# Scaled input and layer-2 sum in PSUM, GpSimd's weight pieces in two parts, halves of an add together

**Profile.** How to read it: one execution, slowest core, us unless ns; L and a number is a source line. 1 busy time by engine, 2 the same in 40 slices (tenths; PEclk the granted TensorE clock), 3 DMA queues, 4 the chain that set the end, 5 groups by cost and what they waited for, 6 DMA issues and landing times. The chain is left out here.

```text
span 1413.6 us, 28855 instructions
## 1 busy us (share of the span) xinstructions
PE 1091.7 (77%) x8805; PEld 1028.2 (73%) x8806; DVE 723.9 (51%) x2080; ACT 557.7 (39%) x1413; POOL 349.5 (25%) x364
## 2 busy tenths in 40 slices
PE   0002669999899799989979999917797798788793
PEld 0002559899799799889979988917787788787793
DVE  1979654565556556456545654224453444444442
ACT  0504224344243343433424434215454455454462
POOL 2474200020101101101010111031443552534521
PEclk9999979999899999999999999857998999999997
DMA  7420110010101101001010110037266345354324
GB/s 210 150 69 0 32 58 1 24 28 11 39 1 38 39 2 38 14 27 38 2 39 6 33 30 14 11 102 227 33 157 152 84 94 138 56 152 96 83 45 113
DMA packets 67289, 87.92 MB, mean 62 GB/s; under 512 B 8992, under 2 KB 58450, under 8 KB 66839
## 3 DMA queue, kind: packets, MB, share of 16 engines
q1 hardware_dynamic: 41074, 54.88, 12.8%
q0 software_dynamic: 26112, 31.71, 11.0%
HBM read 63.87 MB, written 26.67 MB: 64 GB/s over the span
## 5 line engine op out<-in xcount | busy, mean ns | idle before, releaser
L835 PE MATMUL bank<-oh_k,oh_a 128*128 128x125 f16 x1250 | 190.5, 290 | 62.6 <-DVE oh_k L1191 43.5
L196 PE MATMUL bank<-hTh,w_ihh 128*128 128x250 f32 (+1 forms) x624 | 190.4, 305 | 4.8 <-DVE hTl L1427 4.7
L713 ACT ACTIVATE counts<-bank 128x250 f16<-128x250 f32 (+3 forms) x325 | 121.8, 376 | 167.5 <-PE bank L835 164.5
L647 POOL DMA_INDIRECT rows_d<-rows,posu x50 | 65.2, 1305 | 485.5 <-DVE posu L1405 428.5
L1898 DVE TENSOR_TENSOR gTl<-bank,gTh 128x256 fp32r<-128x256 f32 x224 | 93.2, 423 | 172.6 <-ACT gTh L1760 160.3
L1191 DVE TENSOR_TENSOR oh_a<-iota_rep,a_tab 128x512 f16<-128x512 f16 (+1 forms) x325 | 142.7, 439 | 75.4 <-PE bank L835 57.3
L835 PEld LDWEIGHTS bank<-oh_k,oh_a 128*128 128x128 f16 x1250 | 115.6, 119 | 90.2 <-DVE oh_k L1191 42.0
L844 PE MATMUL bank<-counts,xn 128*128 128x250 f16 (+2 forms) x1300 | 173.5, 279 | 3.0 <-issue 2.7
L197 PE MATMUL bank<-hTl,w_ihh 128*128 128x250 f32 (+1 forms) x624 | 175.8, 282 | 0.0
L198 PE MATMUL bank<-hTh,w_ihl 128*128 128x250 f32 (+1 forms) x624 | 175.6, 281 | 0.0
L196 PE MATMUL bank<-w2h,gTh 128*128 128x256 f32 x448 | 133.5, 298 | 51.1 <-DVE gTl L1898 51.0
(11 more groups left out here) (234 smaller groups left out, 2377.0 us busy)
## 6 DMA issues: line engine op xcount, KB each, us to landing
raw_e<-in_L_ffn_W SPq DMA_DIRECT2D x32, 512.0 KB, 6.7
x_blk<-rows_d SPq DMA_DIRECT2D x29, 260.0 KB, 2.8
w1h<-in_L_ffn_W POOLq DMA_DIRECT2D x7, 1024.0 KB, 5.6
w2h<-in_L_ffn_W POOLq DMA_DIRECT2D x7, 1024.0 KB, 8.8
out<-acc_d SPq DMA_DIRECT2D x1, 3125.0 KB, 12.1
raw<-in_L_gnn_W_ih SPq DMA_DIRECT2D x6, 512.0 KB, 3.6
xn_row<-xn_d SPq DMA_DIRECT2D x12, 250.0 KB
x_row<-in_x SPq DMA_DIRECT2D x12, 250.0 KB
```

Source lines behind the costliest of these rows:

```text
L196: nc.tensor.matmul(out, lh, rh, start=start, stop=False)
L647: pool.indirect_dma_start(out=rows_d, out_offset=bass.IndirectOffsetOnAxis(ap=posu[:, u, c:c + 1], axis=0), in_=rows[:, u, :], in_offset=N ...
L713: a_.activation(to, of, ACT.Copy).then_inc(cnt_taken, 1)
L835: ins = t_.matmul(ps_cnt[r % 2][:, u * KEYS:(u + 1) * KEYS], a[:, :, u * HALVES + h], k[:, :, u * HALVES + h], start=(h == 0), stop=(h == ...
```

**Old kernel.**

| | us |
|---|---|
| median of 3 runs | 1413.31 (1412.77 to 1415.90) |
| the profiled execution, its own time | 1416.91 |
| its span in the trace | 1413.6 |
| PE busy | 1091.7 (77%) |
| DVE busy | 723.9 (51%) |
| ACT busy | 557.7 (39%) |
| POOL busy | 349.5 (25%) |
| PE busy from 1180 to 1240 us | 50.04 of 60 |

**Task.**

```python
xe = xn[None, :, :] * ln_g[:, None, :] + ln_b[:, None, :]
h = jax.nn.gelu(jnp.einsum('end,edh->enh', xe, W1) + b1[:, None, :], approximate=False)
y = jnp.einsum('enh,ehd->end', h, W2) + b2[:, None, :]
y_tok = jnp.transpose(y, (1, 0, 2))
sel = jnp.take_along_axis(y_tok, top_idx[:, :, None], axis=1)
out = (weights[:, :, None] * sel).sum(axis=1)
```

**Change tried.** The scaled x stays in its PSUM bank (`ps_x`) and is split from there; b2 is added in place in `ps_y` and the weighting reads it there, so `xT32`, `y_raw` and the semaphore `y_free` go. TensorE's transpose of the next block waits for `xl_ready` in place of `xt_free`, its layer 2 for `y_ready`. VectorE's selection of the token's weight takes three small operations in place of four. `split` runs in two calls of eight pieces, behind `add_block(base)` and behind `add_block(base + 1)`. In `add_block` both halves wait for the whole y, and only the first waits for earlier adds.

```diff
--- before.py
+++ after.py
@@ -1494,13 +1494,10 @@
         w2 = [m_.sbuf(f"w2{q}", [P, 2, MC, DIM], F32R) for q in "hl"]
         b2_b = m_.sbuf("b2_b", [P, EXPERTS * DIM], F32)
         x_blk = m_.sbuf("x_blk", [P, SUB, ROW], F32)
-        xT32 = m_.sbuf("xT32", [P, KC, SLOTS], F32)
         xT = [m_.sbuf(f"xT{q}", [P, KC, SLOTS], F32R) for q in "hl"]
         gT = [m_.sbuf(f"gT{q}", [P, MC, SLOTS], F32R) for q in "hl"]
-        y_raw = m_.sbuf("y_raw", [P, SUB, DIM], F32)
         y = m_.sbuf("y", [P, SUB, DIM], F32)
         meta = m_.sbuf("meta", [P, SUB, 4], F32)
-        first = m_.sbuf("first", [P, SUB], F32)
         part = m_.sbuf("part", [P, 2, SUB], F32)
         wsel = m_.sbuf("wsel", [P, SUB], F32)
         uid = m_.sbuf("uid", [P, SUB], U32)
@@ -1523,8 +1520,8 @@
             sem(n) for n in ("xt_ready", "xt_free", "meta_taken", "xh_ready", "xl_ready"))
         l1_ready = [sem(f"l1_ready{b}") for b in range(4)]
         l1_free = [sem(f"l1_free{b}") for b in range(4)]
-        gh_ready, gl_ready, l2_done, y_free, y_ready, added = (
-            sem(n) for n in ("gh_ready", "gl_ready", "l2_done", "y_free", "y_ready", "added"))
+        gh_ready, gl_ready, l2_done, y_ready, added = (
+            sem(n) for n in ("gh_ready", "gl_ready", "l2_done", "y_ready", "added"))
         mdve, mpool, mapart, mpapart, st_out = (
             sem(n) for n in ("mdve", "mpool", "mapart", "mpapart", "st_out"))
         block = ctx.enter_context(nc.Block())
@@ -1657,10 +1654,11 @@
                 pool.dma_start(w2[0][:, parity, :, :], W2[bass.ds(e, 1), :, :].rearrange(
                     "e (m p) n -> p (e m) n", p=P)).then_inc(w_hi, 16)
 
-            def split(e, pair, parity):
-                pool.wait_ge(w_hi, e * 32)
-                pool.wait_ge(ld_raw_e[parity], (pair + 1) * 64)
-                for j in range(4):
+            def split(e, pair, parity, quarters):
+                if quarters[0] == 0:
+                    pool.wait_ge(w_hi, e * 32)
+                    pool.wait_ge(ld_raw_e[parity], (pair + 1) * 64)
+                for j in quarters:
                     if j < 2:
                         hi, lo = (w[:, parity, j, :] for w in w1)
                     else:
@@ -1681,8 +1679,9 @@
                 for h in range(SUB):
                     at = n * SUB + h
 
-                    pool.wait_ge(y_ready, at + 1)
-                    pool.wait_ge(added, at * 16 + 16)
+                    pool.wait_ge(y_ready, at + 2)
+                    if h == 0:
+                        pool.wait_ge(added, at * 16 + 16)
                     pool.sem_inc(mpapart, 1)
                     pool.indirect_dma_start(
                         out=acc_d, out_offset=bass.IndirectOffsetOnAxis(ap=uid[:, h:h + 1],
@@ -1700,9 +1699,13 @@
                     load_hi(e + 1, 1 - parity)
                 add_block(base)
                 if more:
-                    split(e + 1, pair + parity, 1 - parity)
+                    split(e + 1, pair + parity, 1 - parity, (0, 1))
                 with pool.If(count > 1):
-                    with pool.Fori(1, count) as i:
+                    add_block(base + 1)
+                if more:
+                    split(e + 1, pair + parity, 1 - parity, (2, 3))
+                with pool.If(count > 2):
+                    with pool.Fori(2, count) as i:
                         add_block(base + i)
 
             experts(pool, expert)
@@ -1717,10 +1720,9 @@
                 e = act.value_load(tabi[0:1, bass.ds(n + K_EXP, 1)], min_val=0,
                                    max_val=EXPERTS - 1)
                 act.wait_ge(xt_ready, n + 1)
-                wait_some(act, xl_ready, n * KC)
                 for k in range(KC):
-                    ins = a_.activation(xT32[:, k, :], ps_x[:, k * SLOTS:(k + 1) * SLOTS],
-                                        ACT.Identity,
+                    x = ps_x[:, k * SLOTS:(k + 1) * SLOTS]
+                    ins = a_.activation(x, x, ACT.Identity,
                                         bias=colsT[:, bass.ds(e * KC + (C_LNB + k), 1)],
                                         scale=colsT[:, bass.ds(e * KC + (C_LNG + k), 1)])
                 ins.then_inc(xt_free, 1)
@@ -1730,7 +1732,8 @@
 
                 wait_some(act, l1_ready[3], n * 2)
                 for k in range(KC):
-                    a_.activation(xT[0][:, k, :], xT32[:, k, :], ACT.Copy).then_inc(xh_ready, 1)
+                    a_.activation(xT[0][:, k, :], ps_x[:, k * SLOTS:(k + 1) * SLOTS],
+                                  ACT.Copy).then_inc(xh_ready, 1)
 
 
             a_.activation(spare[:, :], ident[0:1, 0:1], ACT.Gelu)
@@ -1775,11 +1778,11 @@
 
             for b in range(4):
                 pe.sem_inc(l1_free[b], 1)
-            pe.sem_inc(y_free, 1)
+            pe.sem_inc(y_ready, 1)
 
             def transpose_x(n):
                 pe.wait_ge(ld_blk, n * 16 + 16)
-                wait_some(pe, xt_free, n)
+                wait_some(pe, xl_ready, n * KC)
                 for h in range(SUB):
                     for k in range(KC):
                         at = k * SLOTS + h * P
@@ -1809,7 +1812,7 @@
 
                     def layer2(m):
                         if m == 0:
-                            pe.wait_ge(y_free, n + 1)
+                            pe.wait_ge(y_ready, n * SUB + 1)
                             pe.wait_ge(w_lo, (e + 1) * 4)
                         pe.wait_ge(gl_ready, n * MC + (m + 3))
                         for h in range(SUB):
@@ -1870,10 +1873,10 @@
             me.fill(START)
 
             def split_x(n):
+                dve.wait_ge(xh_ready, n * KC + KC)
                 for k in range(KC):
-                    dve.wait_ge(xh_ready, n * KC + (k + 1))
-                    v_.tensor_tensor(xT[1][:, k, :], xT32[:, k, :], xT[0][:, k, :],
-                                     ALU.subtract).then_inc(xl_ready, 1)
+                    v_.tensor_tensor(xT[1][:, k, :], ps_x[:, k * SLOTS:(k + 1) * SLOTS],
+                                     xT[0][:, k, :], ALU.subtract).then_inc(xl_ready, 1)
 
             def take_meta(n):
                 dve.wait_ge(ld_blk, n * 16 + 16)
@@ -1901,33 +1904,25 @@
                             continue
 
                         dve.wait_ge(meta_taken, n + 1)
-                        st.did(v_.tensor_tensor(first[:, :], meta[:, :, 1],
-                                                e_col[:, bass.ds(e, 1)].broadcast_to([P, SUB]),
-                                                ALU.is_equal))
-                        st.settle()
-                        st.did(v_.tensor_tensor(part[:, 0, :], meta[:, :, 2], first[:, :], ALU.mult))
-                        st.did(v_.scalar_tensor_tensor(part[:, 1, :], first[:, :], -1.0,
-                                                       meta[:, :, 3], ALU.add, ALU.mult))
+                        for c, same in enumerate((ALU.is_equal, ALU.not_equal)):
+                            st.did(v_.scalar_tensor_tensor(part[:, c, :], meta[:, :, 1],
+                                                           e_col[:, bass.ds(e, 1)],
+                                                           meta[:, :, 2 + c], same, ALU.mult))
                         st.settle()
                         st.did(v_.tensor_tensor(wsel[:, :], part[:, 0, :], part[:, 1, :],
-                                                ALU.subtract))
+                                                ALU.add))
                     split_x(n + 1)
                     dve.wait_ge(l2_done, n * MC + 2 * MC)
                     for h in range(SUB):
-                        ins = v_.tensor_tensor(y_raw[:, h, :], ps_y[:, h * DIM:(h + 1) * DIM],
-                                               b2_b[:, bass.ds(e * DIM, DIM)], ALU.add)
-                        if h == 0:
-                            st.did(ins)
-                        else:
-                            ins.then_inc(y_free, 1)
+                        o = ps_y[:, h * DIM:(h + 1) * DIM]
+                        st.did(v_.tensor_tensor(o, o, b2_b[:, bass.ds(e * DIM, DIM)], ALU.add))
 
                     dve.wait_ge(added, n * (16 * SUB) + 16)
                     st.did(v_.tensor_copy(uid[:, :], meta[:, :, 0]))
                     st.settle()
-                    dve.wait_ge(y_free, n + 2)
                     for h in range(SUB):
-                        v_.tensor_scalar(y[:, h, :], y_raw[:, h, :], wsel[:, h:h + 1], None,
-                                         ALU.mult).then_inc(y_ready, 1)
+                        v_.tensor_scalar(y[:, h, :], ps_y[:, h * DIM:(h + 1) * DIM],
+                                         wsel[:, h:h + 1], None, ALU.mult).then_inc(y_ready, 1)
                     take_meta(n + 1)
                     st.fill(OUT_STEPS)
```

**After the run.** The edit saved 5.7% of the run time.

The changed kernel takes 1334.15 us (median of 4 runs, 1333.67 to 1335.46) against 1413.04 us of the kernel before on the same chip (median of 4): a ratio of 0.9434, with a 95% interval of 0.9414 to 0.9454. That is 78.9 us less. The forecast was 53 us, so 26 us came from somewhere the sum did not reach.

What follows compares the result with a forecast made beforehand. TensorE was taken to set the pace in the last expert stage, held up by VectorE and late scatter-adds. Savings of 40 + 10 + 3 = 53 us gave a forecast of 1360 us, range 1348 to 1378.

Steps and rivals of the forecast that it cites:

- TensorE sets the pace and waits for VectorE, which waits for adds to land: Last stage, 256-row blocks: TensorE waits 46.2 us for gelu low halves, VectorE 47.2 us for landed scatter-adds, delayed on GpSimd.
- Some 40 of the 46.2 us come back: Last stage: VectorE's wait vanishes and some 40 us of TensorE's wait for gelu low halves with it; a few short waits stay.
- About eight stalls give back 10 us of clock: TensorE behind stalls: matmuls 0.22 us apart against 0.11, some 3 us each, half lost; about eight stalls return another 10 us.
- The sum was complete: Whole kernel: the gain was summed from three terms only, 40 + 10 + 3 = 53 us.
- The end gives 3 us: Kernel's end: last block's second half no longer waits for the first to land, about 4.4 us less 1.6 of issue.
- PSUM costs or gives nothing on the path: Keeping x and the layer-2 sum in PSUM was claimed to cost or give nothing visible on the path.
- The second eight pieces fit before block 2's add: GpSimd in each expert: eight pieces follow block 0, about 7 us; the other eight fit before block 2's adds.
- Half a us lost in each of 28 blocks would make 1425 us: Adverse case: slower in-place PSUM operations on VectorE's path between blocks, nothing won; slower by over 0.2% given 0.04.

**Why the direction was right and the size too small.**

The main cause of the 78.9 us is that GpSimd held the second half of each scatter-add until the first half had landed. Letting both halves of a block go together, and nothing else, took the kernel from 1414.07 to 1344.98 us, seven eighths of the gain.

Before, that wait cost GpSimd 119.0 us in 27 waits. In each expert's first block it pushed back the sixteen weight pieces behind it and so the add of block 1 (23.9 us behind block 0's add). VectorE stood 47.2 us before its cast of the row numbers, and TensorE 46.2 us for the low half of the gelu output. All three waits, 119.0, 47.2 and 46.2 us, are zero in the changed kernel.

The forecast's terms, against what the traces show. The clock's terms are worked out from the distances between the starts of successive matmuls: 0.21 us in slow stretches, 0.117 at full clock; the changed kernel has no such stretch in this stage. The measured terms come from two traced executions, whose spans are 82.0 us apart; the medians are 78.9 us apart.

| term | forecast | measured |
|---|---|---|
| TensorE's waits for the gelu's low half | 40 | 46.2 (46.2 to 0) |
| slow clock behind those waits | 10 | 12.2 (130 slow matmuls x 0.094) |
| waits for the next block's rows | none | 7.4 (12.3 to 4.9) |
| slow clock behind those waits | none | 6.0 (64 x 0.094) |
| the end, last block's first half to the store of the output | 3 | 2.7 (8.32 to 5.66) |
| not attributed | | 7.5 |
| sum | 53 | 82.0 |

- *TensorE sets the pace and waits for VectorE, which waits for adds to land.* Right: in the changed kernel all three waits are zero.
- *Some 40 of the 46.2 us come back.* Too few by 6: the forecast left a few short waits standing, without a row that said which, and none stayed. It was also said that the second half's wait belonged to the delay, but the gain was argued mostly from the pieces. The forecast counted the delay only from the second half of block 0's add on, though in the expert that it read this half had itself left 7.66 us behind the first, after 5.99 us of waiting for the landing. That weight was the wrong way round: with only the pieces in two rows the kernel took 1381.83 us, with only the halves together 1344.98.
- *About eight stalls give back 10 us of clock.* The mechanism was right and the term low, by its own rounding: half of 3 us for each of eight stalls is 12, not 10. There were seven long stalls (4.4 to 7.2 us), each followed by 13 to 28 slow matmuls, together 12.2 us.
- *The sum was complete.* This is the step that failed most: of the 26 us that the forecast missed, it holds 13.4, the gelu's term 6.2 and the clock's 2.2. TensorE's waits for the next block's rows were left out, 12.3 us in 6 waits, as if nothing in the change touched them. They fell by 7.4 us, and the slow clock behind them gave 6.0 more. Once GpSimd no longer waits for the last block's landing, it sends the next expert's 2 MB of weights earlier: 9.65 us ahead of block 0's add in one expert, against 3.14. Before, these loads left at 1195.30 and the rows' load at 1198.21, and TensorE waited 2.85 us for it; after, they left at 1193.70 and 1203.19, and it waited 0.81. The waits follow the halves (4.6 us with the halves alone, 11.6 with the pieces alone, 12.8 with PSUM alone). At all six waits the distances are alike: before, the rows' load left 2.9 to 4.8 us behind the weights' and TensorE started on the rows 4.4 to 6.8 us after it left (the one load that left 4.8 us behind was waited for only 0.24 us); after, it left 9.5 to 10.1 us behind and TensorE started 4.2 to 5.4 us after it. That the cause is the weights' transfer in front of the rows' is argued from these times; no run moved the loads alone. Four of the six waits left a slow stretch of their own, so they cost 13.4 us and not 7.4.
- *The end gives 3 us.* Right: 2.7.
- *What no term held.* The terms that the traces measure add up to 74.5 us. What is left is open: 7.5 us of the 82.0 between the two traces, or 4.4 of the 78.9 between the medians.
- *PSUM costs or gives nothing on the path.* Right: alone it measured 1413.88 against 1414.07 us, and without it the other two parts reach 1333.77.
- *The second eight pieces fit before block 2's add.* Right in the expert looked at: that add was released by y and not by the pieces.
- *Half a us lost in each of 28 blocks would make 1425 us.* The sum is off by 2: it makes 1427. Nothing of it came, as the PSUM part alone shows.

One sentence ahead of the prediction is wrong. It says that both halves of an add wait for the whole y. In the code each half waits for its own part, as before: the 2 in place of the 1 stands only for the count that TensorE now adds to `y_ready` at the start. The trace agrees, with the first half out at once and the second after 0.30 us of idle time. No number rested on it.

**What to carry to other kernels.**

A wait between two parts of one transfer is paid by everything that stands behind it in that engine's order; look there first, before shortening or moving the work behind it. It may go only where the parts touch different rows. Here they do: a token comes to an expert once, and the filler rows have row numbers of their own. When an engine off the path is set free, list what else it issues (here the weight loads) and which waits on the path end on those transfers. Price a TensorE stall with the slow matmuls behind it, counted over all stalls, not over one.

**What the runs showed of the hardware.**

VectorE operations with both inputs, or input and output, in SBUF ran much longer beside GpSimd's pieces: with all operands in SBUF two weightings took 1.62 us beside the pieces and 0.62 apart from them, and two splits of x 1.30 and 0.75. With x and the sum in PSUM two splits took 0.76 us and two weightings 0.88, beside the pieces and apart from them. This agrees with the Trainium skill, "SBUF — State Buffer", "Who interferes with whom", by which VectorE and GpSimd share a pair of ports, taken for the whole instruction. The kernel's time did not move for it (1413.88 us with the PSUM part alone against 1414.07), so this part of VectorE's work had slack.

The length of a stall does not fix its price: a wait of 2.26 us at 1046.76 before left no slow stretch, one of 1.97 us at 1142.80 left 17 slow matmuls.
